# A gated cross-attention block with a mixture of experts: the input is normalised, transposed and projected to queries tile by tile

### What is the reference?

```python
x = x + tanh(g_xattn) * attention(layernorm(x), ctx, ctx, ...)   # 16 heads, head size 8
x = x + tanh(g_ffn) * moe(layernorm(x), ...)                     # 8 experts, top 2, hidden 512
# attention, of which the change touches the queries:
q = (layernorm(x) @ Wq + bq).reshape(B, 56, 16, 8)
k = (ctx @ Wk + bk).reshape(B, 1500, 16, 8)
attn = softmax(q . k / sqrt(8))
```

### Which lines change?

The reciprocal root, the transpose, the copy to xnT, the projection and the bias are each issued once for each tile of 112 tokens. TensorE transposes tile 0 ahead of the second key projection, projects tile 0 behind it and then transposes tile 1; the projection of tile 1 is a new job in FRONT, behind the third key projection and ahead of the first maximum. ScalarE copies tile 1 to xnT behind the two copies of the second key job. VectorE adds the bias of tile 0, spreads the first heads, and then adds the bias of tile 1. The rounding, the low part and the selection still take all 224 tokens at once.

```diff
--- before.py
+++ after.py
@@ -84,7 +84,7 @@
     BANKS = 3
 
 
-    FRONT = [("key", 0, 2), ("max", 0, 0), ("select",), ("max", 0, 1), ("max", 0, 2), ("value", 0, 0),
+    FRONT = [("key", 0, 2), ("query", 1), ("max", 0, 0), ("select",), ("max", 0, 1), ("max", 0, 2), ("value", 0, 0),
              ("max", 0, 3), ("max", 0, 4), ("value", 0, 1), ("max", 0, 5), ("max", 0, 6), ("value", 0, 2),
              ("max", 0, 7), ("max", 0, 8), ("key", 1, 0), ("max", 0, 9), ("max", 0, 10), ("key", 1, 1),
              ("max", 0, 11), ("key", 1, 2), ("max", 0, 12), ("max", 0, 13), ("row", 0, 0), ("value", 1, 0),
@@ -358,11 +358,11 @@
                     "biases": (biases_added, 1)}[job[0]]
 
         bank_wait = {}
-        bank_read = {"misc": (xnT_copied, 1), "pv": None, "first": None, "second": None, "third": None}
+        bank_read = {"misc": (xnT_copied, 2), "pv": None, "first": None, "second": None, "third": None}
         for job in order:
             if job == ("select",):
                 bank_read["first"], bank_read["second"] = (q_mix_copied, 1), (q_mix_copied, 2)
-            elif job[0] != "max":
+            elif job[0] not in ("max", "query"):
                 bank = FRONT_BANKS.get(job, "misc")
                 bank_wait[job] = bank_read[bank]
                 bank_read[bank] = read_of(job)
@@ -475,7 +475,7 @@
                 pool.wait_ge(ln_var[n], tiles.stop)
                 nc.gpsimd.tensor_tensor(out=var_eps[n][:, tiles], in0=mean_var[n][:, tiles, 1], in1=ln_eps_c[:, tiles],
                                         op=ALU.add).then_inc(ln_eps[n], 1)
-                pool.wait_ge(ln_eps[n], tiles.stop if n else 1)
+                pool.wait_ge(ln_eps[n], tiles.stop)
                 nc.gpsimd.tensor_tensor(out=rstd[n][:, tiles], in0=var_eps[n][:, tiles], in1=minus_half[:, tiles],
                                         op=ALU.pow).then_inc(ln_rstd[n], 1)
 
@@ -559,10 +559,11 @@
             for k in range(2):
                 value_ones(k)
             pool.wait_ge(consts_ready, 4)
-            root(0, slice(0, TILES))
+            for t in range(TILES):
+                root(0, slice(t, t + 1))
             pool.wait_ge(query_w_loaded, 16)
             split_low(0, 0)
-            pool.wait_ge(q_copied, 1)
+            pool.wait_ge(q_copied, 2)
 
             pool.wait_ge(q_rounded, 1)
             nc.gpsimd.tensor_tensor(out=q_low[:], in0=q_full[:], in1=q_round[:].bitcast(F32), op=ALU.subtract
@@ -679,10 +680,13 @@
             nc.scalar.activation(select[:, :, 4:5], ident_quads, ACT.Copy).then_inc(select_ready, 1)
             nc.scalar.activation(ident_r[:], ident, ACT.Copy).then_inc(ident_r_ready, 1)
             key_job(0, 0)
-            act.wait_ge(xn_transposed, 1)
-            nc.scalar.activation(xnT[:], misc_ps[:, 0:TOK], ACT.Copy).then_inc(xnT_copied, 1)
-            key_job(0, 1)
-            act.wait_ge(q_copied, 1)
+            for t in range(TILES):
+                act.wait_ge(xn_transposed, t + 1)
+                nc.scalar.activation(xnT[:, t * TP:(t + 1) * TP], misc_ps[:, t * TP:(t + 1) * TP], ACT.Copy
+                                     ).then_inc(xnT_copied, 1)
+                if t == 0:
+                    key_job(0, 1)
+            act.wait_ge(q_copied, 2)
             nc.scalar.activation(q_round[:], q_full[:], ACT.Copy).then_inc(q_rounded, 1)
             for job in FRONT:
                 if job == ("select",):
@@ -745,7 +749,7 @@
                 nc.vector.bn_aggr(mean_var[n][:, t], stats[n][:, t]).then_inc(ln_var[n], 1)
 
             def norm_apply(n, t, dst, src):
-                dve.wait_ge(ln_rstd[n], t + 1 if n else 1)
+                dve.wait_ge(ln_rstd[n], t + 1)
                 nc.vector.tensor_scalar(dst, src, mean_var[n][:, t, 0:1], rstd[n][:, t:t + 1],
                                         ALU.subtract, ALU.mult).then_inc(ln_done[n], 1)
 
@@ -905,13 +909,18 @@
             for g in range(2):
                 first_key_ones(g)
             dve.wait_ge(x_loaded, 16)
+            def copy_queries(t):
+
+                tokens = slice(t * TP, (t + 1) * TP)
+                dve.wait_ge(q_projected, t + 1)
+                nc.vector.tensor_scalar(q_full[:, tokens], scores_ps[:, 0, tokens], bq_c, None, ALU.add
+                                        ).then_inc(q_copied, 1)
+
             for t in range(TILES):
                 norm_stats(0, t, x_nat[:, t])
             for t in range(TILES):
                 norm_apply(0, t, xn[:, t], x_nat[:, t])
-            dve.wait_ge(q_projected, 1)
-            nc.vector.tensor_scalar(q_full[:], scores_ps[:, 0, 0:TOK], bq_c, None, ALU.add).then_inc(q_copied, 1)
-
+            copy_queries(0)
             dve.wait_ge(q_copied, 1)
             heads8 = slice(0, HEADS // 2)
             nc.vector.tensor_tensor(
@@ -919,6 +928,7 @@
                 q_full[:, 0:NQ].rearrange("p (a q) -> p a q", a=1).to_broadcast([P, HEADS // 2, NQ]),
                 head_mask[:, heads8].rearrange("p (h a) -> p h a", a=1).to_broadcast([P, HEADS // 2, NQ]),
                 ALU.mult).then_inc(first_heads_ready, 1)
+            copy_queries(1)
             for job in FRONT:
                 do(job)
 
@@ -1196,14 +1206,25 @@
                 mm(misc_ps[:, 0:448], warm[:, 0:P], warm[:, 0:448], start=True, stop=True)
             pe.wait_ge(key_w_loaded, 16)
             key_job(0, 0)
-            pe.wait_ge(ln_done[0], 2)
-            for t in range(TILES):
-                last = nc.tensor.transpose(misc_ps[:, t * TP:(t + 1) * TP], xn[:, t], ident[0:TP, 0:TP])
-            last.then_inc(xn_transposed, 1)
+            def transpose_input(t):
+
+                pe.wait_ge(ln_done[0], t + 1)
+                nc.tensor.transpose(misc_ps[:, t * TP:(t + 1) * TP], xn[:, t], ident[0:TP, 0:TP]
+                                    ).then_inc(xn_transposed, 1)
+
+            def project_queries(t):
+
+                tokens = slice(t * TP, (t + 1) * TP)
+                pe.wait_ge(xnT_copied, t + 1)
+                if t:
+                    pe.wait_ge(q_copied, t)
+                mm(scores_ps[:, 0, tokens], wq, xnT[:, tokens], start=True, stop=True).then_inc(q_projected, 1)
+
+            transpose_input(0)
             key_job(0, 1)
-            pe.wait_ge(xnT_copied, 1)
             pe.wait_ge(query_w_loaded, 16)
-            mm(scores_ps[:, 0, 0:TOK], wq, xnT[:], start=True, stop=True).then_inc(q_projected, 1)
+            project_queries(0)
+            transpose_input(1)
 
             def do(job):
                 if job[0] == "key":
@@ -1214,6 +1235,8 @@
                     max_job(*job[1:])
                 elif job[0] == "row":
                     row_job(*job[1:])
+                elif job[0] == "query":
+                    project_queries(job[1])
                 elif job[0] == "select":
                     select_quads()
                 elif job[0] == "acc":
```

### What does the profiler show before the change?

How to read it: one execution, slowest core, us unless ns; L and a number is a source line. 1 busy time by engine, 2 the same in 40 slices (tenths; PEclk the granted TensorE clock), 3 DMA queues, 4 the chain that set the end, 5 groups by cost and what they waited for, 6 DMA issues and landing times.

```text
span 136.6 us, 3770 instructions; the slowest of 8 cores (134.3 to 136.6 us)
## 1 busy us (share of the span) xinstructions
PE 129.3 (95%) x1498; PEld 110.0 (81%) x1498; DVE 85.2 (62%) x189; ACT 82.4 (60%) x173; POOL 55.6 (41%) x74
## 2 busy tenths in 40 slices
PE   6898999999999999999999999999999979999993
PEld 3244966888887898888798888789998969999992
DVE  5515799859977565676586688653833356576442
ACT  3236544788767788785886556776755790347300
POOL 5216979949995923975990020004000002400000
PEclk9999999999999999999999999999999999999999
DMA  2992389999980499700199959994000000000000
GB/s 48 220 253 58 74 187 217 207 237 227 244 239 34 89 199 234 161 2 5 25 200 224 209 139 345 237 371 172 5 0 5 0 0 0 5 2 17 0 5 17
DMA packets 5344, 16.77 MB, mean 123 GB/s; under 512 B 1231, under 2 KB 2476, under 8 KB 5326
## 3 DMA queue, kind: packets, MB, share of 16 engines
q1 hardware_dynamic: 5038, 16.25, 49.1%
q10 hardware_dynamic: 288, 0.27, 0.8%
HBM read 7.15 MB, written 0.11 MB: 53 GB/s over the span
## 4 chain that ended last, share of the span: by engine, by line
PE 83%; DVE 6%; DMA 3%; issue 3%; ACT 2%; SPq 1%; ACTq 0%
PE pv_ps L1103 15%; PE scores_ps L1090 14%; PE prep_ps L1033 13%; PE prep_ps L1189 10%; PE misc_ps L1054 6%; PE prep_ps L1173 5%; PE scores_ps L1173 5%; DMA ctx_gelu<-ctxT_dram 3%; DVE part_max L755 3%; PE scores_ps L1006 2%; PE pv_ps L1006 2%; PE misc_ps L1043 2%; PE misc_ps L1012 1%; ACT prob_all L704 1%; PE misc_ps L1015 1%
## 5 line engine op out<-in xcount | busy, mean ns | idle before, releaser
L755 DVE TENSOR_REDUCE part_max<-prep_ps 128x1 f32<-128x500 f32 x84 | 53.2, 673 | 21.8 <-PE prep_ps L1033 21.5
L704 ACT ACTIVATE prob_all<-scores_ps 125x448 f32<-125x448 f32 x96 | 46.4, 547 | 10.2 <-PE scores_ps L1090 9.8
L1090 PE MATMUL scores_ps<-q_quad,keys 97*125 97x224 f32 x192 | 36.7, 282 | 1.1 <-ACT q_quad L639 0.7
L1090 PEld LDWEIGHTS scores_ps<-q_quad,keys 97*125 97x125 f32 x192 | 31.8, 188 | 5.1 <-issue 2.1
L1033 PE MATMUL prep_ps<-key_h,q_h 128*128 128x500 f32 x84 | 35.0, 428 | 0.4 <-DVE q_h L917 0.4
L1103 PE MATMUL pv_ps<-prob_all,val_gelu 125*17 125x112 f32 x768 | 21.5, 260 | 0.0
L1033 PEld LDWEIGHTS prep_ps<-key_h,q_h 128*128 128x128 f32 x84 | 15.7, 191 | 4.2 <-issue 2.2
L1103 PEld LDWEIGHTS pv_ps<-prob_all,val_gelu 125*17 125x17 f32 x768 | 17.5, 97 | 1.8
L539 POOL TENSOR_TENSOR key_l<-key_full,key_h 128x500 fp32r<-128x500 f32 x12 | 15.0, 1252 | 3.8 <-ACT key_full L631 3.1
L476 POOL TENSOR_TENSOR var_eps<-mean_var,ln_eps_c 112x1 f32<-112x1 f32 (+1 forms) x3 | 0.6, 191 | 31.9 <-DVE mean_var L745 31.9
L527 POOL TENSOR_TENSOR key_h<-key_full,zero 128x500 fp32r<-128x500 f32 x9 | 9.2, 1019 | 4.8 <-ACT key_full L631 4.8
(11 more groups left out here) (121 smaller groups left out, 164.3 us busy)
## 6 DMA issues: line engine op xcount, KB each, us to landing
keys<-key_h SPq DMA_DIRECT2D x28, 187.5 KB, 4.2
w<-W_dram SPq DMA_DIRECT2D x8, 512.0 KB, 10.1
keys<-key_l SPq DMA_DIRECT2D x14, 187.5 KB, 4.2
ctx_gelu<-ctxT_dram SPq DMA_DIRECT2D x3, 562.5 KB, 5.8
ctx_gelu<-ctxT_dram SPq DMA_DIRECT2D x3, 187.5 KB, 5.0
keys<-key_h SPq DMA_DIRECT2D x4, 125.0 KB, 2.3
keys<-key_h SPq DMA_DIRECT2D x4, 62.5 KB, 2.0
keys<-key_l SPq DMA_DIRECT2D x2, 125.0 KB, 2.3
```

What stands on the lines that cost most here:

```text
L704: nc.scalar.activation(prob_of(u), scores_ps[0:KP, u % BANKS, 0:HALF], ACT.Exp, scale=SCALE).then_inc(exp_done, 1)
L755: nc.vector.reduce_max(part_max[:, m, g:g + 1], max_bank(b, i)[:, 0:CK], AX_X).then_inc(max_reduced, 1)
L1090: last = mm(scores_ps[0:KP, u % BANKS, (g % 2) * QN:(g % 2 + 1) * QN], keys[0:KS, b % 2, g, t], q_quad[b % 2][0:KS, g], start=True, stop=True)
```

### How long did it take before?

| | us |
|---|---|
| median of 3 runs | 137.82 |
| lowest and highest | 137.21, 139.25 |
| the profiled execution, its time | 138.4 |
| the profiled execution, span of the slowest core | 136.6 |
| the profiled execution, spans of the 8 cores | 134.3 to 136.6 |

### Did it help?

Run time went up by 1.2%.

The changed kernel takes 139.45 us (median of 20 executions), the kernel before 137.38 us beside it. The ratio is 1.0116, 95% interval 1.0088 to 1.0144: slower by 1.2%, about 1.6 us.

What follows compares the result with a forecast made beforehand. The prediction took one serial chain ending in the selection matmuls as the bound where the change acts. The selection starts 0.8 us later and nothing absorbs it: 137.82 + 0.8 = 138.6 us, range 137.6 to 139.6 us.

Steps and rivals of the forecast that it cites:

- What bounds the stage: Before the selection: it needs q_round and q_low of all 224 tokens, so one early tile does not open it.
- What the forecast gave the first tile: Front of the kernel: half-size projection and q_full copy let the first maximum be ready a few tenths earlier.
- Which wait makes it late: On ScalarE: second tile's xnT copy waits behind both copies of the second key job, ending at 11.65 us.
- The sum of 0.8 us: From key copies to selection: xnT copy, projection, q_full, q_round, q_low in series; selection at about 13.85 us instead of 13.02.
- One credit: Second key projection on TensorE: one transpose fewer ahead, half of 0.37 us; key copies end at 11.65 us, not 11.83.
- its base: Time of the kernel before, 137.82 us, to which the forecast added 0.8 us.
- That nothing absorbs it: Behind the selection: TensorE is busy 5.70 of 5.70 us from 14.30 to 20.00, so the whole rest shifts 0.8 us.
- a tail, at about 141 us: TensorE's longer pause before the selection costs it speed after it; slower by over 2% was given 0.06.

### Why the prediction had the direction and half of the size

The change made the kernel slower by 1.2% (ratio 1.0116, interval 1.0088 to 1.0144; 139.45 us against 137.38). Its main cause is that the selection matmuls start late, because the second tile's queries are ready late: in the profiled executions the median start over the cores goes from 10.97 to 12.28 us. The lateness costs twice. It shifts all that follows, and it leaves TensorE a pause of 1.16 to 1.46 us, behind which, on some cores, the granted clock goes from 2.4 to 1.2 GHz; those cores then take 12.8 us instead of 11.2 from the selection to the first score unit.

- **What bounds the stage.** The forecast was that all 224 tokens must be rounded and split before the selection, so that an early first tile opens nothing. That held. With the steps still in halves but in the old order the kernel took 137.07 us (ratio 0.9967, interval 0.9926 to 1.0009), so the halves cost nothing that can be measured; the order costs. What the forecast gave the first tile did not come: the first maximum was to be ready a few tenths earlier, and it started at a median of 10.47 us, 10.30 before, with the new projection job ahead of it on TensorE.
- **Which wait makes it late.** The forecast put it on ScalarE: the second xnT copy behind both key copies. The trace shows that copy starting as the last key copy ends. With both copies moved ahead of the key copies alone, the selection started 0.4 us earlier (11.87 us). What remained was the third key projection on TensorE, between the two query projections, and VectorE's spread of the first heads ahead of the second bias; both ended together, and moving both back brought the start to 10.91 us. So the copy's place is one part, and the place of the projection and the bias the other, that the forecast did not name; how it divides between these two was not separated.
- **The sum of 0.8 us.** From the end of the key copies to the selection the forecast had 2.2 us (13.85 - 11.65) against 1.19 before; the trace of a core with the full clock has 2.38. The 0.2 us between them is the projection of the second tile: 0.36 us was taken, as for one matmul, and the trace has two, with 0.56 from the end of the copy (10.07) to the bias (10.63). One credit did not come either: the second key projection was to start 0.19 us earlier, since one transpose fewer stands ahead of it, but on that core it waited for its input by DMA and started at 7.70, where it was 7.40 before. So this chain is some 1.2 us longer than before, not 0.8. Over the executions compared, the median span of a core at full clock is 135.9 us, against 134.9 in 29 executions of the kernel before: 1.0 us. The time, which is that of the slowest core, shows a little less where no clock falls: 138.14 us, 0.76 above 137.38. That the forecast time of 138.6 lies as near as it does to 139.45 is partly luck: its base, a median of three, was 137.82, 0.44 above the median of twenty.
- **That nothing absorbs it.** This held. In the profiled executions of both kernels every core at full clock ends 123.5 to 123.7 us after its selection starts, and every core whose clock fell 125.2 us after; no later wait takes anything up. In the kernel before, GpSimd's 0.94 us spread put ahead of q_low gave 138.05 us in the executions without a fall of the clock.
- **The step that failed** is the clock. The forecast named TensorE's longer pause and what it might cost in speed, but only as a tail, at about 141 us. It is the common case: 13 of 17 executions have at least one core whose mean granted clock is 0.988 or 0.987, and they take 139.46 us, 1.3 us more than those without. With five useless matmuls put into the pause the selection stayed late, the clock held in 7 of 8 executions, and the time was 138.27 us (ratio 1.0069). With the selection made late in the kernel before, by the order on GpSimd alone, the clock fell in 7 of 10 executions, and those took 139.36 us; as it stands, the kernel before shows it in 1 of 29. So the pause brings the fall, and no halving is needed for it.

The Trainium skill's page "TensorE: Matmul & The Clock Gate", section "What's actually happening", says that the clock has two levels and that the gate goes by how busy the array has been of late. The traces here agree: on one core of the changed kernel the granted clock is 0.50 from 14 to 16 us, behind the pause, and 1.00 in that stretch once the pause is filled with matmuls.

The forecast's sum therefore lacked a second term, 1.6 us on each core that falls (12.8 - 11.2), of which the time shows 1.3, as the core that falls need not be the one that starts last: in the profiled execution the latest selection, at 12.54 us, was on a core that kept 1.00, and those on the three that fell were at 11.72, 12.14 and 12.51.

What stays open is why, of two cores with the same pause, one falls and the other does not: one core paused 1.45 us ahead of the selection and fell, another paused 1.44 us in the same execution and kept 1.00. The length of the pause alone does not tell: with both copies moved ahead of the key copies all eight cores paused 1.05 to 1.18 us and kept 1.00 in the profiled execution (2 of 7 executions show a fall), while in the kernel before, with q_low made late by the order on GpSimd, pauses of 1.01 to 1.09 us were followed by a fall on three cores. Some executions are long for a reason that is not the clock: in 5 of 29 of the kernel before one core takes 136.6 to 136.9 us at full clock; in its profiled execution the one long core starts its second key projection at 8.84 us, the others at 7.39 to 7.82, which fits a late input, but no run tested it. The change with only the second tile's projection moved ahead of the third key projection was not tried.

### What carries over to other kernels?

A chain cut into tiles gains only where the consumer can start on one tile; where it needs all, look at when the last tile arrives, and at what its steps have been put behind on every engine in order. When a change lets TensorE wait longer for anything, count the wait twice: once as the delay, and once as the chance that the matmuls behind it run at the lower clock; with eight cores and the slowest as the time, a chance per core becomes the common case (here 18 of 136 cores fell, in 13 of 17 executions). The row of the granted clock and the view by core show this at a glance.

### What did the hardware show that was not expected?

A pause of about 1 to 1.5 us was enough, on some cores and not on others, to bring the granted clock down: 1.45 us on a core of the change, 1.01 us on a core of the kernel before with q_low made late by the order on GpSimd, where the clock was then 0.50 from 12 to 14 us. It came on three of eight cores in the profiled executions of both. Work whose result nobody reads kept the clock up and, by the medians, paid for itself: 138.27 us with the five matmuls, 139.45 without (the intervals of their ratios to the kernel before overlap).
